# Layer 1's attention over heads: from products summed by an identity matrix to block-diagonal products of eight tokens

**Profile.** The page is one execution under the profiler, slowest core; times in us unless marked ns, Lnnn a source line. Parts: engine busy times, 40 slices in busy tenths (PEclk is TensorE's granted clock), DMA queues, the critical chain, the costliest instruction groups (busy, mean ns, idle before and its releaser), DMA issues.

```text
span 875.9 us, 11714 instructions
## 1 busy us (share of the span) xinstructions
PE 746.7 (85%) x4128; PEld 510.9 (58%) x4168; DVE 644.9 (74%) x1338; ACT 329.4 (38%) x787; POOL 270.8 (31%) x209
## 2 busy tenths in 40 slices
PE   4999987789899999999999987958776876567997
PEld 2444455555466666665655775846555666455776
DVE  4565566767776868768778465989999996548886
ACT  3320045655565646556665132411000000145342
POOL 0000023334344444444443122525444453043000
PEclk8999989999999999999999998978888879669999
DMA  8200000002000000000002300000000101100000
GB/s 330 96 1 28 23 7 1 2 1 97 24 20 1 1 1 1 1 1 1 1 0 75 117 1 1 1 1 1 0 7 7 12 7 19 48 1 1 13 13 25
DMA packets 29945, 21.64 MB, mean 25 GB/s; under 512 B 18448, under 2 KB 26944, under 8 KB 29632
## 3 DMA queue, kind: packets, MB, share of 16 engines
q1 hardware_dynamic: 29888, 20.89, 7.6%
HBM read 18.79 MB, written 2.10 MB: 24 GB/s over the span
## 4 chain that ended last, share of the span: by engine, by line
PE 58%; DVE 27%; issue 8%; ACT 5%; DMA 1%; POOL 0%; SPq 0%; ACTq 0%; DVEq 0%; POOLq 0%
PE psS L1248 30%; PE psO L1248 11%; PE psM L1248 7%; PE psT L1354 6%; DVE q_region L1013 3%; DVE q_region L1057 2%; DVE negmax L911 2%; DVE q_region L1022 2%; PE psT L1248 2%; DVE pt_region L921 1%; DVE wkv_region L904 1%; DVE pt_region L1046 1%; ACT wq_region L601 1%; PE psT L1594 1%; DVE wq_region L1046 1%
## 5 line engine op out<-in xcount | busy, mean ns | idle before, releaser
L443 POOL TENSOR_TENSOR wq_region<-wq_region,rinv 128x128 f32<-128x128 f32 (+7 forms) x128 | 146.7, 1146 | 282.7 <-DVE rinv L899 282.7
L1248 PE MATMUL psS<-k_region,q_region 128*128 128x512 f32 (+5 forms) x704 | 199.2, 409 | 16.1 <-DVE q_region L1212 9.0
L1248 PEld LDWEIGHTS psS<-k_region,q_region 128*128 128x128 f32 (+1 forms) x704 | 99.4, 152 | 72.1 <-issue 50.1
L911 DVE TENSOR_REDUCE negmax<-psS 128x1 f32<-128x128 f32 (+7 forms) x128 | 95.8, 749 | 46.5 <-PE psS L1248 45.8
L590 ACT ACTIVATE pt_region<-psT 128x512 bf16<-128x512 f32 (+3 forms) x192 | 87.2, 489 | 110.2 <-PE psT L1354 109.5
L1248 PE MATMUL psO<-pt_region,v_region 128*128 128x512 bf16 x398 | 106.4, 381 | 21.7 <-DVE wkv_region L904 18.6
L601 ACT ACTIVATE wq_region<-psS,negmax 128x128 f32<-128x128 f32 (+7 forms) x128 | 94.8, 741 | 57.2 <-DVE negmax L911 56.1
L921 DVE TENSOR_TENSOR pt_region<-psT,pt_region 128x512 bf16<-128x512 f32 (+3 forms) x192 | 100.4, 551 | 16.9 <-ACT pt_region L590 16.2
L1248 PE MATMUL psT<-q_region,ident 128*128 128x256 f32 x256 | 75.7, 467 | 30.6 <-DVE q_region L1022 28.9
L1354 PE MATMUL psT<-ident,wq_region 128*128 128x128 f32 x576 | 86.2, 277 | 0.7 <-DVE pt_region L921 0.6
L1248 PEld LDWEIGHTS psT<-q_region,ident 128*128 128x128 f32 x256 | 61.1, 242 | 43.7 <-DVE q_region L1022 32.1
(11 more groups left out here) (204 smaller groups left out, 1085.2 us busy)
## 6 DMA issues: line engine op xcount, KB each, us to landing
wq_region<-in_wq SPq DMA_DIRECT2D x1, 2048.0 KB, 12.6
pt_region<-in_wo SPq DMA_DIRECT2D x4, 512.0 KB, 10.3
k_region<-in_w SPq DMA_DIRECT2D x2, 792.0 KB, 4.9
pt_region<-in_wmod SPq DMA_DIRECT2D x1, 1536.0 KB, 15.8
x<-in_x SPq DMA_DIRECT2D x2, 512.0 KB, 5.8
wkv_region<-in_wkv SPq DMA_DIRECT2D x1, 1024.0 KB, 8.5
pt_region<-in_wmod SPq DMA_DIRECT2D x1, 1024.0 KB, 13.1
q_region<-in_wg SPq DMA_DIRECT2D x1, 1024.0 KB, 4.9
```

Source lines behind the costliest of these rows:

```text
L443: g.tensor_tensor(probs[:, u % 4, 0:w], probs[:, u % 4, 0:w], rinv[:, u % 4:u % 4 + 1].to_broadcast([P, w]), ALU.mult).then_inc(normed, 1)
L911: v.tensor_reduce(negmax[:, u % 4:u % 4 + 1], psS[:, 2 * (u % 2):2 * (u % 2) + 2, :] .rearrange("p a n -> p (a n)")[:, 0:w], AX.X, ALU.max ...
L1248: return te.matmul(out_, lhsT=lhsT, rhs=rhs, start=start, stop=stop)
```

**Timings so far.**

| what | value |
|---|---|
| time, median of three runs | 879.39 us |
| profiled execution: its span | 875.9 us |
| profiled execution: its own time | not recorded apart; the three runs took 877.44, 879.39 and 879.42 us |
| busy share: PE / PEld / DVE / ACT / POOL | 85% / 58% / 74% / 38% / 31% |
| 600 to 720 us, mean busy time of 20 us: DVE / PE / POOL / ACT | 19.6 / 14.8 / 9.6 / 0.7 us |
| granted TensorE clock, in slices of 20 us from 600 to 720 us | 0.78, 0.84, 0.84, 0.84, 0.84, 0.76 |
| starts of the last two score products of a tile (L1022) | 690.31 and 709.45 us |
| last store of a tile to HBM, start and time | 740.47 us, 2.98 us |
| first product of the output projection | 750.07 us |

**Reference program.**

```python
h = _layernorm(x, axis=-1) * (1 + ca) + sa
q = (x @ Wq.T + bq).reshape(B, S, H, D)        # S = 1024, H = 16, D = 16
k = (x @ Wk.T + bk).reshape(B, S, H, D)
v = (x @ Wv.T + bv).reshape(B, S, H, D)
q = _apply_rope(q, cos, sin)
k = _apply_rope(k, cos, sin)
qk = jnp.einsum('bshd,bstd->bsht', q, k) / jnp.sqrt(jnp.float32(D))
att = jax.nn.softmax(qk, axis=-1)
out = jnp.einsum('bsht,bstd->bshd', att, v)
out = jnp.swapaxes(out, 1, 2).reshape(B, S, E)
return out @ Wo.T + bo
```

**Patch.** Each tile's queries, keys and values are stored to HBM as they are after rope, and loaded again so that a partition holds one head of one of eight tokens (8 x 16 = 128 partitions), with 16 such groups of eight tokens side by side. Queries and keys are turned on TensorE. ScalarE writes the queries into a block-diagonal tile with eight scaled copies (the scale is 1 on its own block's partitions and 0 on the others); the values are loaded straight into the diagonal blocks of a tile that GpSimd zeroed once. TensorE then makes the scores with 16 products (128x128 by 128x16) a tile, and the weighed values with 16 more, between which the probabilities are turned. The weighed values come out in the layout of the projection's input, so the store, the load and the transposes ahead of the projection are gone. In the diff, removed bodies that are printed above are left out.

```diff
-    HPE = 8
+    JT = P // H1
+    NS = P // JT
...
+        vblk = [slot(1, 2).rearrange("p (s n) -> p s n", s=NS), slot(2, 3).rearrange("p (s n) -> p s n", s=NS)]
+        qblk = [slot(3, 4).rearrange("p (s n) -> p s n", s=NS),
+                pt_region[:, 4096:6144].rearrange("p (s n) -> p s n", s=NS)]
+        qk_in = peT[:, :].rearrange("p (b m n) -> p b m n", b=2, m=2)
+        kT1 = pt_region[:, 6144:6656].rearrange("p (b n) -> p b n", b=2)
+        pT1 = pt_region[:, 7424:7936].rearrange("p (b n) -> p b n", b=2)
+        aT = slot(7, 8).bitcast(BF16).rearrange("p (w m n) -> p w m n", w=2, m=2)
...
-        scratch = nc.dram_tensor("head_shuffle", [H1, S, D1], F32, kind="Internal").ap()
+        scratch = nc.dram_tensor("qkv_rows", [S, 3 * E], F32, kind="Internal").ap()
...
+        def tile_rows(a, t):
+            return a.rearrange("p m (h b) -> p b m h", h=H1)[:, JT * t:JT * (t + 1), :, :]
+        def v_bank(t):
+            return psS[:, 3 if t == 1 else 2, 0:E]
+        def values_bank(t):
+            return psO if t % 2 == 0 else psS[:, 3, :]
+        def values_ps(t):
+            return values_bank(t)[:, 0:E].rearrange("p (b m h) -> p b m h", m=2, h=H1)
...
+            sp.dma_start(blk, d["blk"]).then_inc(loaded["blk"], 16)
+            def part_in(t, j, part):
+                return scratch[t * P:(t + 1) * P, part * E:(part + 1) * E] \
+                    .rearrange("(s j) (h n) -> j h s n", j=JT, h=H1)[j]
+            def load_values(t):
+                if t < 2:
+                    sp.wait_ge(vblk_zero, t + 1)
+                else:
+                    sp.wait_ge(av_ps, t - 1)
+                for j in range(JT):
+                    sp.dma_start(vblk[t % 2][j * H1:(j + 1) * H1, :, j * D1:(j + 1) * D1], part_in(t, j, 2)) \
+                        .then_inc(v_loaded[t], 16)
             for t in range(NT):
...
+                sp.wait_ge(rows_ready, t + 1)
+                sp.dma_start(scratch[t * P:(t + 1) * P, :], rows[:, t % 2, :]).then_inc(rows_out[t], 16)
+                sp.wait_ge(rows_out[t], 16)
+                if t >= 2:
+                    sp.wait_ge(qk_T, t - 1)
+                for j in range(JT):
+                    for m in range(2):
+                        sp.dma_start(qk_in[j * H1:(j + 1) * H1, t % 2, m, :].rearrange("p (s n) -> p s n", s=NS),
+                                     part_in(t, j, m)).then_inc(qk_loaded[t], 16)
+                if t >= 1:
+                    load_values(t - 1)
+            load_values(NT - 1)
...
+            pool.wait_ge(w_lo, 4)
+            for b in range(2):
+                g.memset(vblk[b], 0.0).then_inc(vblk_zero, 1)
...
-            def head_attention(t):
-                if 1 <= t <= NT:
+            def queries_out(t, n0, n1):
+                if n0 == 0:
+                    act.wait_ge(loaded["blk"], 16)
+                    if t >= 2:
+                        act.wait_ge(s_ps, t - 1)
+                src = psM[:, 0:E].rearrange("p (s n) -> p s n", s=NS)
+                for c in range(n0, n1):
+                    s.activation(qblk[t % 2][:, :, c * H1:(c + 1) * H1], src, ACT.Copy, scale=blk[:, c:c + 1]) \
+                        .then_inc(qblk_ready, 1)
+            def head_step(t):
+                if t + 1 < NT:
+                    act.wait_ge(qk_T, t + 2)
+                    if t >= 1:
+                        act.wait_ge(s_ps, t)
+                    s.activation(kT1[:, (t + 1) % 2, :], psM[:, E:2 * E], ACT.Copy).then_inc(kT1_ready, 1)
+                if 0 <= t - 1 < NT:
                     act.wait_ge(sub_ready, t)
                     if t >= 3:
-                        act.wait_ge(prod2b_ready, t - 2)
+                        act.wait_ge(p1_T, t - 2)
                     s.activation(e1[:, (t - 1) % 2, :], ssub, ACT.Exp, scale=SCALE1).then_inc(e1_ready, 1)
+                if t + 1 < NT:
+                    queries_out(t + 1, 0, 4)
+                if 0 <= t - 1 < NT:
+                    act.wait_ge(p1_T, t)
+                    if t >= 3:
+                        act.wait_ge(av_ps, t - 2)
+                    s.activation(pT1[:, (t - 1) % 2, :], psT[:, (t - 1) % 2, E:2 * E], ACT.Copy).then_inc(pT1_ready, 1)
+                if 0 <= t - 2 < NT:
+                    act.wait_ge(av_ps, t - 1)
+                    s.activation(tile_rows(aT[:, 0], t - 2), values_ps(t - 2), ACT.Copy).then_inc(a_hi, 1)
+                if t + 1 < NT:
+                    queries_out(t + 1, 4, JT)
...
-            def score_products(t):
+            def rope_rows(t):
                 b = t % 2
                 if t == 0:
                     dve.wait_ge(loaded["b1a"], 16)
                     dve.wait_ge(loaded["rope"], 32)
                 dve.wait_ge(qkv_ps, t + 1)
-                if t >= 3:
-                    dve.wait_ge(prod2b_ready, t - 2)
-                v.tensor_tensor(vb[:, t % 3, :], psS[:, 2 + b, 0:E], b1a[:, 2 * E:3 * E], ALU.add).then_inc(ve_chain, 1)
+                if t >= 2:
+                    dve.wait_ge(rows_out[t - 2], 16)
+                v.tensor_tensor(rows[:, b, 2 * E:3 * E], v_bank(t), b1a[:, 2 * E:3 * E], ALU.add) \
+                    .then_inc(ve_chain, 1)
                 n[0] += 1
-                v.tensor_tensor(qkb[:, b, :], psS[:, b, :], b1a[:, 0:2 * E], ALU.add).then_inc(qkv_read, 1)
+                v.tensor_tensor(qkb, psS[:, b, :], b1a[:, 0:2 * E], ALU.add).then_inc(qkv_read, 1)
                 dve.wait_ge(qkv_read, t + 1)
                 heads = 2 * H1
-                q4 = qkb[:, b, :].rearrange("p (h d c) -> p h d c", h=heads, c=2)
+                q4 = qkb.rearrange("p (h d c) -> p h d c", h=heads, c=2)
                 b4 = ropeB.rearrange("p (h d c) -> p h d c", h=heads, c=2)
                 cos = ropeC[:, t, :].unsqueeze(1).to_broadcast([P, heads, D1])
                 sin = ropeS[:, t, :].rearrange("p (d c) -> p d c", c=2)
...
                         .then_inc(ve_chain, 1)
                     n[0] += 1
                 link(v.tensor_tensor(ropeA.rearrange("p (h d) -> p h d", h=heads),
...
+                                     qkb.rearrange("p (h d) -> p h d", h=heads), cos, ALU.mult))
+                v.tensor_tensor(rows[:, b, 0:2 * E], ropeA, ropeB, ALU.add).then_inc(rows_ready, 1)
+                dve.wait_ge(rows_ready, t + 1)
             def softmax_in(t):
...
+                dve.wait_ge(s_ps, t + 1)
+                ps = psT[:, t % 2, 0:E].rearrange("p (s n) -> p s n", s=NS)
+                link(v.tensor_reduce(m1, ps, AX.X, ALU.max))
+                v.tensor_tensor(ssub.rearrange("p (s n) -> p s n", s=NS), ps,
+                                m1.unsqueeze(2).to_broadcast([P, NS, H1]), ALU.subtract).then_inc(sub_ready, 1)
+            def softmax_out(t):
                 dve.wait_ge(e1_ready, t + 1)
...
+                eb = e1[:, t % 2, :].rearrange("p (s n) -> p s n", s=NS)
+                link(v.tensor_reduce(r1, eb, AX.X, ALU.add))
+                link(v.reciprocal(r1, r1))
+                v.tensor_tensor(eb, eb, r1.unsqueeze(2).to_broadcast([P, NS, H1]), ALU.mult).then_inc(p1_ready, 1)
+            def heads_low(t):
+                dve.wait_ge(a_hi, t + 1)
+                v.tensor_tensor(tile_rows(aT[:, 1], t), values_ps(t), tile_rows(aT[:, 0], t), ALU.subtract) \
+                    .then_inc(a_lo, 1)
+            def head_step(t):
+                if 0 <= t - 1 < NT:
                     softmax_in(t - 1)
-                if t >= 3:
-                    heads_out(t - 3)
+                    softmax_out(t - 1)
+                if 0 <= t - 2 < NT:
+                    heads_low(t - 2)
+                if 2 <= t + 3 < NT:
+                    rope_rows(t + 3)
             for t in EXPERTS_LEFT:
                 if t == NT:
-                    head_attention(0)
+                    rope_rows(0)
+                    rope_rows(1)
                 experts0(t)
-            for t in range(1, NT + 3):
-                head_attention(t)
+            for t in range(-1, NT + 2):
+                head_step(t)
...
-                    pe.wait_ge(qkv_read, t - 1)
+                    pe.wait_ge(qkv_read, t if t >= 3 else 1)
                 ts_ = slice(t * P, (t + 1) * P)
-                for bank, c0, c1 in ((t % 2, 0, 2 * E), (2 + t % 2, 2 * E, 3 * E)):
+                for bank, c0, c1 in ((psS[:, t % 2, :], 0, 2 * E), (v_bank(t), 2 * E, 3 * E)):
                     for k in range(KE):
-                        ins = three(psS[:, bank, 0:c1 - c0], h_hl[:, 0, k, ts_], h_hl[:, 1, k, ts_],
+                        ins = three(bank, h_hl[:, 0, k, ts_], h_hl[:, 1, k, ts_],
                                     w1a[:, 0, k, c0:c1], w1a[:, 1, k, c0:c1], k == 0, k == KE - 1)
                 ins.then_inc(qkv_ps, 1)
...
+            def turn_qk(t):
+                pe.wait_ge(qk_loaded[t], 32 * JT)
+                if t == 0:
+                    pe.wait_ge(c_ready, NT)
+                else:
+                    pe.wait_ge(qblk_ready, JT * t)
```

(141 more changed lines are left out.)

63 lines of the change are left out of this document (removed).

**Forecast.** VectorE's limit was to give way to the sync queue at 15.5 us a tile: projection 42 us earlier, 3 us for transposes, 4 us from the expert stage, about 48 us off 879.4, so 831 us, between 803 and 872.

**Outcome.** Slower: a run takes 1.1% more time than it did.

The changed kernel takes 888.61 us (median of four runs, 885.12 to 889.59), the kernel before, run beside it, 879.02 us (median of four runs, 877.44 to 879.42): a ratio of 1.011, interval 1.0093 to 1.0126, so it is slower by 1.1%. Its profiled execution took 889.59 us with a span of 887.8 us.

The account below looks back on a forecast made before the run.

Parts of the forecast that it names:

- about 14 us, the new limit, likely 15.5: Sync queue, per tile: 24 load issues 10.3 us plus the store's landing and issue; 15.5 with the 64-byte packets.
- last landing, values and copies add 10: Between the eight tiles' end near 698 us and the output projection's start near 708: 10 us more.
- the forecast's own price of 7.5 us for 32: TensorE's 32 small fp32 products a tile: 7.5 us, from eight of such a shape taking 1.88 us.
- a row with eight records in 1.88 us: Profile row of the kernel before, read as eight small fp32 products on TensorE taking 1.88 us.
- the forecast's sum: Tile 0's rows near 574 us, eight tiles end near 698, plus 10: projection starts near 708 instead of 750.07.
- eight cycles of 15.5 us: Stretch after tile 0's rows near 574 us: eight tiles at the queue's 15.5 us end near 698.
- The 4 us from the experts' stage: Expert stage: 4 us may be gained from the score product leaving it.
- 3 us forecast for the transposes left out: Output projection: it no longer transposes, 3 us less.
- The strongest case named for slower: 24 loads of 256 scattered packets cost over 1 us each; at 1.1, a tile 30 us, kernel about 947; slower: 0.12.
- The figure of about 800 us at TensorE's pace: Kernel time if TensorE's 11 us a tile (small products, transposes, QKV products) set the pace: about 800 us.

**Why the prediction was wrong.**

The forecast was 831 us, between 803 and 872, faster with a chance of 0.86; the changed kernel took 888.6 us against 879.0 us.

**The main cause is a closed loop between the sync queue and TensorE**, worth 34.7 us: with the loads of the values issued one tile later and nothing else changed, the kernel took 853.9 us, 2.8% faster than the kernel before. The queue's idle time makes 30.9 us of it, and eight value loads that moved behind the last query load 3.9 us. In the changed kernel the value loads of a tile wait for a value tile that TensorE frees only behind its work on the next tile's queries and keys, and the next store and its 16 loads stand behind them in the same queue. From the fourth tile on the queue stood idle 5.9 to 8.8 us a tile and a tile took 20.8 to 23.8 us, more than the 19.2 us that VectorE had taken. With an extra bf16 product of 256 columns before every small one the order was again worth 31.0 us (858.0 against 889.0 us).

**The step that failed first** is "about 14 us, the new limit, likely 15.5" a tile. It added up the queue's own work and took it for the period. As the queue's work it was right: 14.6 and 15.6 us for the tiles before the loop closed, and 14.2 to 15.1 us with the order changed. But a sum of one resource's work is its period only if it waits for nobody, and the wait was in the diff: `load_values` begins with a wait for TensorE's value products two tiles back, ahead of everything the queue does next.

**The second step that failed is the tail**, "last landing, values and copies add 10". In the changed kernel it was 43.1 us from the last queries and keys, landed and turned next, to the projection. The term had none of TensorE's small products, though 88 of the kernel's 256 are still to come there; at the forecast's own price of 7.5 us for 32 they would have been 20.6 us. They took 37.2 us, because the price was off too. It came from a row with eight records in 1.88 us; an fp32 product leaves two records, so the row showed four products, at a granted clock of 0.50. At that clock eight of the changed kernel's products took 3.41 us and 32 took 13.6 us; at 1.00 eight took 1.71 us. The 7.5 us are near the price at the full clock by luck. With these products alone turned to bf16, on top of the changed order, the tail went from 43.1 to 19.8 us and the kernel from 853.9 to 827.9 us. What the products cost with the loop still closed wasn't tried.

Laid against the forecast's sum, the projection started 55.7 us late, at 763.8 us and not near 708: the first rows went to memory at 579.2 us and not near 574 (5 us); from there to the last queries and keys, landed, it was 141.4 us and not 124 (17 us); the tail was 43.1 us and not 10 (33 us). Only 17 us show of the loop's 34.7, because eight cycles of 15.5 us were too many: with the loop open this stretch took 107.9 us, as the first two cycles have no value loads in them and the last value loads come behind it. In the same way it is partly luck that the kernel with the order changed and the products in bf16 took 827.9 us, near the forecast 831: its stretch of loads was shorter than forecast and its tail, at 19.8 us, still twice as long. The 4 us from the experts' stage can't be seen either, since the first rows came later and not earlier. So opening the loop alone makes the kernel faster than the one before, while of the miss against the sum the tail is the larger part.

**What was right:** VectorE and GpSimd left the path (VectorE was busy 3.3 to 6.0 us in 20 from 660 to 760 us, where it had been 19.6 up to 720), the issue of a load cost the same 0.45 us, and the queue was an engine to watch. Behind the projection's first product the changed kernel was 1.8 us shorter, of 3 us forecast for the transposes left out. The strongest case named for slower, 24 loads at over 1 us each, didn't come about: 64-byte packets landed in a median 2.0 us, and the DMA engines were busy 0.21 to 0.34 of the time while the loads ran. Slower came with loads of just the expected cost, through their order. The figure of about 800 us at TensorE's pace, 11 us a tile, rests on the same price of the small products: with three of a tile's 24 loads left TensorE took 14.7 to 15.5 us a tile and the kernel 841.5 us (one run), so that by this run a faster queue alone would not have brought 831 us.

**The clock** was not a term of the forecast. Its own share isn't settled: no run had the changed kernel's products at the full clock without added work. With two wide products in front of each small one the clock rose from 0.50 to 1.00, and the kernel took the same time as without them, 855.0 (one run) against 853.9 us. An estimate from the two measured prices of a group, 1.71 and 3.41 us: the eleven groups of the tail would take 18.8 us at the full clock and not 37.2 us, so up to 18 of the 26.0 us that bf16 gave may be had from the clock alone.

**What to carry to other kernels.**

A queue that issues in order is an engine of its own: write its waits down beside its work, and look for a wait on the consumer that stands ahead of the producer's next load. Moving that wait behind the loads it doesn't concern was worth 34.7 us here. Count products by instructions of the code, not by records, note the granted clock of the row that a price comes from, and count what is left in the pipeline when the last load has landed. A product that streams few columns is better priced from a row of its own shape and type than by its columns: at the clock of 0.50 eight bf16 products of 256 columns, put between eight fp32 products of 16, added 0.22 us to 3.41 us. That their weight loads set this pace is what the rows suggest (weight loads were under way for 20.00 of 20 us); no run varied them alone.

**What the hardware showed that was not expected.**

- TensorE busy 20.00 of 20 us was granted half its clock, when it ran fp32 products of a 128x128 weight load and 16 columns, and also with one bf16 product of 256 columns ahead of each; with two it was granted 1.00. The Trainium skill, in "TensorE: Matmul & The Clock Gate", Part 1 (The HAM clock gate), says that the clock is set by how busy TensorE has been recently. If busy is read as the share of time in a profile, these runs disagree.
- At the same granted clock of 0.50 eight such products took 3.41 us in fp32 and 0.22 us in bf16, a factor of 15 where two passes became one. The weight load's median record was 333 ns in fp32 and 104 ns in bf16, and the bf16 loads overlapped, since the products start every 28 ns. The Trainium skill, in "TensorE: Matmul & The Clock Gate", Weight-path perf modes, says that a fast way of loading weights is used for full loads of 128 that are not fp32; the trace agrees in direction. A pass went from 213 ns (3.41 us for 16) to 28 ns, a factor of 7.6, where that page of the Trainium skill gives about two, measured, for the weight load.
- ScalarE's write of the values in the projection's layout, 256 bf16 elements in strides, took 1.31 us and VectorE's 1.33 us, where fp32 operations of 256 elements without strides took 0.38 to 0.42 us.
